# Graph layer on one core: how far TensorE and VectorE trail GpSimd's gathers in the first two passes (9 and 5 tiles, then 6 and 3)

**Profile.** The page is one execution under the profiler, slowest core; times in us unless marked ns, Lnnn a source line. Parts: engine busy times, 40 slices in busy tenths (PEclk is TensorE's granted clock), DMA queues, the critical chain, the costliest instruction groups (busy, mean ns, idle before and its releaser), DMA issues.

```text
span 1663.6 us, 21782 instructions
## 1 busy us (share of the span) xinstructions
PE 1253.5 (75%) x6275; PEld 988.9 (59%) x6275; DVE 1063.6 (64%) x2767; ACT 367.4 (22%) x1224; POOL 929.5 (56%) x921
## 2 busy tenths in 40 slices
PE   3796676788888778786786766876668767787898
PEld 2686565677676667573554544654446545555787
DVE  8879777777776866344665565656566656665322
ACT  0442011110000000001232232323223322233232
POOL 0587766655665665556665656666666656661000
PEclk9898787877787788857888877887888888888999
DMA  7114343543443333534533333633333433341122
GB/s 236 47 67 66 92 120 108 117 118 105 112 118 108 107 109 110 114 70 116 105 98 101 101 100 102 109 97 105 102 105 106 105 99 106 105 111 29 36 76 72
DMA packets 164248, 166.74 MB, mean 100 GB/s; under 512 B 85171, under 2 KB 136391, under 8 KB 164140
## 3 DMA queue, kind: packets, MB, share of 16 engines
q0 software_dynamic: 40544, 108.37, 24.7%
q1 hardware_dynamic: 102428, 37.71, 9.4%
q10 hardware_dynamic: 21168, 19.35, 3.9%
HBM read 136.86 MB, written 28.49 MB: 99 GB/s over the span
## 4 chain that ended last, share of the span: by engine, by line
PE 39%; DVE 26%; another core or an unknown queue 16%; issue 13%; ACT 4%; DMA 1%; POOL 0%; DVEq 0%; SPq 0%; POOLq 0%; ACTq 0%
PE bank L1698 38%; DVE S L1290 3%; DVE big L967 3%; DVE big L937 2%; DVE S L1118 1%; DVE big L928 1%; DVE neg L1328 1%; ACT big L1640 1%; DVE lg L1316 1%; DVE hm L1311 1%; DVE ag L1301 1%; DVE big L921 1%; DVE big L952 1%; DVE big L945 1%
## 5 line engine op out<-in xcount | busy, mean ns | idle before, releaser
L834 POOL DMA_INDIRECT rows<-gated_rows_dram,ring_i x516 | 511.8, 992 | 295.1 <-issue 151.2
L1698 PE MATMUL bank<-rows,S 128*128 128x257 f32 (+1 forms) x2254 | 605.8, 408 | 79.4 <-issue 50.4
L1698 PEld LDWEIGHTS bank<-rows,S 128*128 128x128 f32 x2254 | 448.2, 205 | 204.7 <-issue 121.0
L736 POOL DMA_INDIRECT rows<-gated_rows_dram,lg x294 | 290.0, 986 | 194.1 <-PE bank L1698 95.7
L1698 PE MATMUL bank<-big 128*104 128x80 f32 (+3 forms) x1849 | 249.2, 302 | 99.5 <-DVE big L967 53.2
L1698 PEld LDWEIGHTS bank<-big 128*104 128x104 f32 (+2 forms) x1849 | 242.8, 219 | 112.1 <-issue 107.6
L1698 PE MATMUL bank<-Wxs,xT 128*128 128x512 f32 x196 | 150.2, 910 | 100.1 <-ACT xT L1627 99.9
L1290 DVE TENSOR_SCALAR S<-iota,lof,srec 128x128 f32<-128x128 f32 x588 | 165.4, 355 | 4.7 <-remote 4.5
L1301 DVE TENSOR_TENSOR ag<-bank,ovr 128x257 f32<-128x257 f32 x49 | 20.9, 427 | 206.5 <-remote 102.6
L1698 PEld LDWEIGHTS bank<-Wxs,xT 128*128 128x128 f32 x196 | 47.9, 270 | 155.2 <-ACT xT L1627 107.0
L1547 ACT COPY ovr<-bank 128x257 f32<-128x257 f32 x98 | 36.8, 375 | 335.2 <-PE bank L1698 276.1
(11 more groups left out here) (258 smaller groups left out, 1474.3 us busy)
## 6 DMA issues: line engine op xcount, KB each, us to landing
overflow_sums_dram<-ovr ACTq DMA_DIRECT2D x98, 128.5 KB
rows<-gated_rows_dram,ring_i POOLq DMA_INDIRECT x516
gated_rows_dram<-rows SPq DMA_DIRECT2D x49, 128.5 KB, 2.4
ovr<-overflow_sums_dram SPq DMA_DIRECT2D x49, 128.5 KB
rows<-gated_rows_dram SPq DMA_DIRECT2D x49, 128.5 KB
out_dram<-S SPq DMA_DIRECT2D x48, 128.0 KB, 1.7
rows<-gated_rows_dram,lg POOLq DMA_INDIRECT x294
res<-in_x_dram SPq DMA_DIRECT2D x1, 4352.0 KB
```

Of the source, the lines that this page charges most:

```text
L736: pool.indirect_dma_start(rows[:, turn(n), :], None, gtab[:, :], bass.IndirectOffsetOnAxis(ap=ring1[:, n:n + 1], axis=0)).then_inc(s_row[t ...
L834: pool.indirect_dma_start(rows[:, slot(b, u), :], None, gtab[:, :], bass.IndirectOffsetOnAxis(ap=ring_i[:, b // CH % 2, n:n + 1], axis=0)) ...
L1698: return nc.tensor.matmul(o, l, r, start=start, stop=stop, skip_group_check=True)
```

**Timings so far.**

| what | value |
|---|---|
| median of 3 runs | 1673.46 us |
| profiled execution, its own time | 1665.41 us |
| its span | 1663.6 us |
| PE busy / PEld busy | 1253.5 us (75%) / 988.9 us (59%) |
| DVE busy | 1063.6 us (64%) |
| POOL busy | 929.5 us (56%) |
| ACT busy | 367.4 us (22%) |
| mean granted TensorE clock | 0.837 |

**Computes.**

```python
support = x @ W                       # x is the layernormed input
r_D = sigmoid(support @ a2)
gated = r_D * support
msg = gated[col] * edge_values[:, None]
out = segment_sum(msg, row, num_segments=n)
sumnorm = segment_sum(edge_values * r_D[col, 0], row, num_segments=n)
out = out / sumnorm[:, None]
l_D = softplus(out @ a1)
out = elu(maximum(out, 0.0) + l_D * minimum(out, 0.0))
# x = x + out; then x = x + slice_attention(layernorm(x))
```

**Patch.** TensorE and ScalarE take `share(g, LAG)` and VectorE takes `share(g, SLAG)`. The ring and the ranges that GpSimd fetches are as before; the ranges behind the last stage, which begin at `EARLY - LAG` and `EARLY - SLAG`, move with the two numbers.

```diff
@@ -559,7 +559,7 @@
             return lo + max(0, (hi - lo) * (g - STARTS[w])) // (end - STARTS[w])
 
         early = {g: (begun(g), begun(g + 1)) for g in range(G1, NG)}
-        LAG, SLAG = 9, 5
+        LAG, SLAG = 6, 3
 
         def share(g, late):
             lo, hi = (max(0, n - late) for n in early[g])
```

**Outcome.** Change in run time: +0.93%.

The kernel with the change takes 1683.32 us (median of 6 runs, 1677.94 to 1690.04) beside 1671.46 us for the kernel before (6 runs): a ratio of 1.0093, 95% interval 1.0057 to 1.0130. The medians are 11.9 us (0.7%) apart, and the ratio of the runs stands for 15.5 us (0.9%); so it is slower by 12 to 16 us. The profiled executions have spans of 1676.1 and 1663.6 us, 12.5 us apart.

A forecast was written before the change was run, and what follows sets the result against it. The prediction took the TensorE-VectorE loop through the histogram, not GpSimd, as the bound. Steady stages 0 us, first stage at most 2.4 us more, tail at most 1 us back: sum 0 to +2 us, 1674 us, range 1666 to 1683.

The forecast's parts named there:

- That GpSimd's wait would move and reach nobody: Histogram stages: 15 GpSimd issues take 19 of 23 us, so its wait moves, neither falling nor reaching TensorE.
- Steady stages: 0 us: Histogram stages between the first stage and the tail: the change costs or gains 0 us there.
- What bounds the stretch: Between 250 and 700 us: TensorE-VectorE loop through the histogram bounds; VectorE waits 40.8 us for ranks, TensorE 18.8 for one-hots.
- That the selection matrices would stay in time: Gathered tiles: VectorE's lead over TensorE shrinks from four tiles to three, still a group ahead at each place.
- The first stage, 0 to 2.4 us more: First histogram stage: TensorE takes three more tiles, at most 3 x 0.8 = 2.4 us.
- The tail, at most 1 us back: End of the stretch: three fewer tiles on TensorE, but GpSimd sets the tail, so at most 1 us returns.
- The way to slower: Histogram stages: selection matrices and evacuations just in time cost 0.5 us a stage, 1684 us; slower by over 0.5%: 0.16.

**Why the prediction was wrong.**

It forecast no change: 1674 us, with 72 in 100 for a time within 0.5%. Measured was 1683.32 us beside 1671.46 us, slower by 0.7% (medians) to 0.9% (ratio of the runs), just past the range of 1666 to 1683 us.

The main cause is the place of GpSimd's two scatters per stage in its fixed order of gathers and scatters. TensorE now multiplies a tile three places earlier in each stage, so ring slots come free earlier, and GpSimd arrives at its first scatter before there is anything to scatter: the sorted runs that ScalarE copies out of PSUM behind TensorE's `put` products. Before, the scatter began 3.3 us (median) after that copy began; after the change it was 1.31 us in each of the 17 stages from 7 to 24, so GpSimd stood waiting for the copy every time, and the wait ahead of the scatters grew from 10.6 us in 414.4 us to 64.6 us in 432.5 us. Two runs show it from both sides. With the kernel before and nothing but the scatters moved three tiles earlier in GpSimd's order the time was 1687.02 us beside 1669.88 us, the whole loss. With the change kept and the scatters moved three tiles later it was 1675.49 us beside the same 1669.88 us, half to two thirds of the loss regained.

The steps, one by one:

- **That GpSimd's wait would move and reach nobody.** This step failed. The wait moved as said, and the prediction even named that the scatter now waits for a TensorE that has gone three tiles further. But it counted GpSimd's work (15 issues of 1.27 us, 19 us of a stage of 23) and took the rest for free slack, wherever it lies. What was missed is that the wait for a ring slot and the wait for the runs fall at different points of TensorE's stage. A release in the first case lets GpSimd start before the scatter, in the second only with it. With the place of the scatters alone changed, the kernel lost 17 us.
- **Steady stages: 0 us.** Timed from one rank reduction of VectorE to the next, they cost 1.06 us each (24.4 to 25.4 us; the 23 us of the prediction was short of both), 18.1 us over 17 stages. This is the term of the sum that failed.
- **What bounds the stretch.** The prediction named TensorE's waits for VectorE (18.8 us for one-hots, 9.7 us for selection matrices) and left out TensorE's largest idle time, which no engine explains. Between 300 and 700 us it was 57.7 us before, as the line shows, and 81.2 us after the change:

```profile
PE bank L1698 <- issue: 57.7, 67, 2.7
```

- **That the selection matrices would stay in time.** Right. VectorE alone three tiles behind GpSimd gave 1670.47 us beside 1669.88 us, no change, and even with TensorE one tile behind VectorE the waits for these matrices ahead of row products were 0.8 us.
- **The first stage, 0 to 2.4 us more.** Nothing of it shows; stage 7 was reached 2.3 us sooner. The 0.8 us a tile was high: eight matmuls of row products, four tiles, take 1.90 us.
- **The tail, at most 1 us back.** Right: 0.6 us from stage 24 to the main pass, and GpSimd's last gathers set it, as before.
- **The way to slower.** The size was near (0.5 us a stage was said, 1.06 measured), but not by what it named, matrices and evacuations just in time: TensorE waited 2.3 us for evacuations ahead of row products in the 17 stages. That its 1684 us lies next to the measured 1683.32 us is luck.

How the place of the scatters costs the other engines time is only partly shown. Two things are seen in the traces, both while GpSimd issues its DMAs without a pause.

The first is a stretch in which TensorE's instructions come slowly though no other engine holds it, one in most stages of the kernel before and of the change. Counted here are three or more rows of the timeline in a row, each of at most four weight loads and behind at least 0.35 us of unexplained idle time. The second is a late start of VectorE: it is idle, TensorE's products for the ranks have ended, and it begins 5 us or more after that. From stage 7 to stage 24, in the profiled execution of each kernel:

| kernel | 17 stages, us | slow stretches, us | late starts, us |
|---|---|---|---|
| before | 414 | 80 | none |
| VectorE alone nearer to GpSimd | 420 | 48 | 1, 9.6 |
| the change | 432 | 124 | none |
| TensorE and ScalarE alone nearer | 431 | 104 | 1, 7.7 |
| before, scatters three tiles earlier | 434 | 111 | 1, 7.4 |
| the change, scatters three tiles later | 428 | 23 | 4, 41.4 |
| before, with a wait added in GpSimd's order | 452 | 51 | 5, 56.2 |
| the change, with the same wait added | 480 | 75 | 10, 107.1 |

So neither column alone sets the length of the stages: with the scatters later the slow stretches nearly go, and late starts take their place. In the kernel before, with the change and with the scatters earlier, 47 of 51 slow stretches begin 8 to 13 us after GpSimd has started again from a wait (median 11.4, 10.1 and 10.1 us). With the change and with the scatters earlier 33 of 35 end between 0.1 us before and 2.7 us after GpSimd stops; in the kernel before the ends are scattered. What the change moves is what lies there: 28 of 85 steps of the slow stretches are `put` products before, 85 of 116 after it, 83 of 104 with the scatters earlier. The unexplained idle time ahead of these products was 68.1, 85.3 and 75.6 us in the three slow kernels (the change, TensorE's part alone, scatters earlier) and 38.4, 33.4 and 19.7 us in the kernel before, with VectorE's part alone and with the scatters later. A put's matmul takes about 0.10 us at full pace (32 in 3.13 us), a matmul of a row product 0.24 us (8 in 1.90 us), so steps of 0.70 us cost a put more; and VectorE, which refills what the put reads, waits behind it (54.5 us in place of 38.7 us).

The late starts go with the same runs of GpSimd (issues with at most 0.5 us of idle time between them). Of the 144 rank reductions of stages 7 to 24 in the eight traces, the products were done at most 1.0 us into such a run in 32, and VectorE began at most 0.7 us later. In 71 they were done 1.0 to 4.3 us into it, and VectorE began 0 to 4.0 us later. In 23 they were done 5.4 us or more into it, and VectorE began 3.7 to 14.5 us later, every time. (The other 18 lie between these bounds or outside such runs.) The two kernels with an added wait in GpSimd's order, 3.6% and 3.4% slower than the kernel before, have 16 of these 23.

All of this goes together in time; no run isolates it, and that the long runs of GpSimd cause it is argued, not shown. The added wait was meant to split the runs, but left some of up to 20 us. What makes TensorE slow and VectorE late in them stays open.

One candidate does not fit. The queue that fetches instructions for what must be TensorE (it has 12,550 recorded instructions, VectorE 2,767) moved 52 packets and 0.85 MB, 16.3 KB each. The Trainium skill, page "Runtime: NRT & Kernel Launch", section "Instruction fetch mechanics", states that an engine's instructions are refilled in blocks of 16 KiB, 256 instructions; the trace agrees in size. In the kernel before these packets drift against the stage, from 4 to 5 us behind the rank reduction (stages 15 to 19) to 5 us ahead of it (stage 25), while the slow stretches begin 6 to 10 us behind it in all but one case. So the slow stretches do not follow the arrival of these blocks.

**What to carry to other kernels.**

Where an engine issues two kinds of work in one fixed order, with different releases (here gathers held by ring slots, scatters held by another engine's result), moving its consumer moves the point at which it meets the second kind. Look at how long the second kind's input has been ready when it is issued: here 3.3 us (median) before and 1.31 us after in every stage, and a distance that is the same each time says that the engine stood waiting. When such a distance is moved by some tiles, move the fixed points in the issuing order with it and time both.

Slack by count of work is not slack by phase: GpSimd was busy for about 60% of the stretch in both kernels, and yet moving its two scatters, with no instruction more or less, cost 17 us.

A wait is not always for the work it is put down to. Compare when the awaited work ended with when the waiter began: here VectorE's longest wait ahead of its rank reduction, 14.5 us, began after the ranks had been made.

**What the runs showed of the hardware.**

TensorE's issue slows to steps of 0.70 to 0.73 us, or a multiple, in most stages, at a granted clock of 0.76 to 0.86 over the 50 us stretches around, while GpSimd issues indirect DMAs 1.26 us apart without a pause. In the timeline after, 8.5 us of one stage (538.25 to 546.78) go into the rest of a put that elsewhere takes 3.13 us whole. In the 17 stages such stretches sum to 80 us in the kernel before, 124 us with the change, and 23 us with the change and the scatters later.

VectorE began with ranks that TensorE had made 5.4 us or more into such a run of GpSimd 3.7 to 14.5 us late (23 of 23 cases), and with ranks made in its first 1.0 us at most 0.7 us late (32 of 32). Whether GpSimd's run is the cause was not tested by a run of its own.
